# Moving one unit's spatial gates into the other unit's convolution, and finishing the last image group on VectorE with a third storing queue

## The chip, the cores and the metric

The kernel runs on one core of a Trainium2 chip. The time is the device time of one execution in microseconds (us); lower is better. All times below are us unless marked ns. Five engines work side by side: TensorE (PE, with its weight loads as PEld), VectorE (DVE), ScalarE (ACT), GpSimd (POOL) and SyncE (SP), which here only issues transfers. They are ordered by semaphores that the program sets and waits for.

## The reference, cut to what matters

The input holds 16 images of 32 channels and 32 x 32 pixels. A first block mixes 16 expert kernels per image into one 3x3 convolution, and gates its result twice, by channel and by pixel. A second block is a quantised residual block of two 3x3 convolutions.

```python
# first block
w = einsum('be,eoihw->boihw', softmax(router(mean(x))), experts)
out = conv3x3(x, w)                        # per image
out = out * sigmoid(mlp(mean(out over pixels)))        # channel gate
sp = concat([mean(out over channels), max(out over channels)])
out = out * sigmoid(bn(conv7x7(sp, sa_w)))             # spatial gate
x = out + x
# second block
out = pact(bn(conv3x3(x, quant(w1))), a1)
out = pact(bn(conv3x3(out, quant(w2))), a2)
y = clip(round(round(out / s3) * s3 + round(x / s3) * s3 ...))
```

## The kernel before, in words

The 16 images are two *units* (u = 0, 1) of eight images. A unit has four *groups* r = 0..3; a group is a tile of 128 partitions by 512 pixels. Each unit passes three convolutions: kind 0 (the mixed one, `first_product`, L748), kind 1 (`second_product`, L760) and kind 2 (`third_product`, L772). `tap_products(kind, u, n)` issues the 16 products of one of nine taps. TensorE's program runs them in the order (0, 0), (0, 1), (1, 0), (2, 0), (1, 1), (2, 1), written as (kind, unit); between them stand the small steps of the gates. All orders are written out by hand, one list per engine, and each engine works its list strictly in order.

The steps of one unit between its first and its second convolution are these:

- `empty_first(u, r)`: the group leaves its PSUM bank for `conv`, with its channel sums; r = 0, 2 by ScalarE (L374), r = 1, 3 by VectorE (L583).
- `chan_hidden`, `chan_gate`: two tiny products (L817, L822), ScalarE's activations (L379, L384) and VectorE's `chan_gate` (L588, L589). Then ScalarE scales the four groups, `chan_scale` (L399).
- `turn_pixels(u, r)`: four transposes of a group to pixels by channels (L834), into one of two banks, `turn_ps`. VectorE reduces them to mean and maximum, `pixel_stats` (L596). A turn waits until the group two before it has been reduced.
- `spatial_conv(u)`: six products with a band matrix into `misc_ps` (L847).
- `spatial_gate(u)`: ScalarE's exponential (L404), VectorE's addition and reciprocals (L601, L605).
- `gate_widen(u, r)` on ScalarE (L411) and `spread_gates(u, r)` on TensorE (L860): the gate is spread to all channels in a PSUM bank, `gate_bank`.
- `apply_gate` on VectorE (L610) multiplies the group; `add_x` adds the input, r = 0, 1 on GpSimd (L317), r = 2, 3 on VectorE (L615). The result is `y`, which the second convolution of the unit reads (`wait_y`).

`keep_warm` (L866) issues products of zeros that nobody reads. In unit 0 the gate banks are the four `conv_ps` banks of the first convolution, so each spread waits until unit 1's first convolution has left its bank.

At the end of a unit `quantise(2, u, r)` takes a bank to `levels` (ScalarE L422 for r = 0, 2; VectorE L628 for r = 1, 3), VectorE makes `ratio` (L645) and `total` (L651), and ScalarE's `finish` (L427) writes the group to `conv`. Four stores of 64 KB carry a group out: two issued by SP (L266), two by GpSimd (L341), each queue in the order of the groups. The last convolution (2, 1) runs its last four taps first for rows 0, 1 and then for rows 2, 3.

## Time and profile before

| | |
|---|---|
| median of 3 runs | 104.24 (104.23 to 104.73) |
| profiled execution | 104.3 |
| its span, first to last instruction | 102.4 |
| PE busy in the span | 86.1 (84%) |
| DVE, ACT, POOL busy | 56.7, 39.1, 26.3 |
| mean granted TensorE clock | 0.95 |

The profiled execution's time holds 1.9 more than the span, ahead of the first and behind the last instruction. The rows further down come from this one execution; their first column is the time since the span's start. A matmul group's busy time is the time from its first start to its last modelled end, so a busy PE is not a PE at its peak.

### The profile page before, as it was taken

To read this page: it belongs to the slowest core of one execution; us is meant where nothing else is said; L and a number is where in the kernel's file an instruction comes from. 1 tells how busy PE (TensorE), PEld (TensorE's weight loads), DVE (VectorE), ACT (ScalarE), POOL (GpSimd) and SP (SyncE) were. 2 spreads that over 40 slices of the span, in tenths; PEclk is the share of its full clock that TensorE was granted. 3 is DMA by queue.
4 is the path that set the end of the run, shared out by engine and by line. 5 is a ranking of instruction groups with operands and counts; after the bars stand their busy time and mean duration, and the time that the engine had idled before them with its cause. 6 is when DMAs were issued, how large, how long until landed. Compare 5 with 4: busy or idle time off the path is not lost.

```text
span 102.4 us, 4288 instructions
## 1 busy us (share of the span) xinstructions
PE 86.1 (84%) x1931; PEld 50.3 (49%) x1931; DVE 56.7 (55%) x144; ACT 39.1 (38%) x93; POOL 26.3 (26%) x52
## 2 busy tenths in 40 slices
PE   5999999899979999979959999994989997976000
PEld 2334349367435546536635565773547853931000
DVE  1166465988056667556893902697398017068800
ACT  3245210981067400358940006911764125037310
POOL 1062300100000610003655000257908702003570
PEclk9999999999999999999999999999999999995555
DMA  2997223223321233200000000000006620001652
GB/s 51 362 421 315 97 98 83 103 92 109 102 88 55 81 99 109 87 15 0 0 6 0 6 0 6 0 6 0 6 6 176 168 78 0 6 0 29 183 136 69
DMA packets 4129, 8.32 MB, mean 81 GB/s; under 512 B 784, under 2 KB 1552, under 8 KB 4112
## 3 DMA queue, kind: packets, MB, share of 16 engines
q1 hardware_dynamic: 3312, 6.82, 19.3%
q0 software_dynamic: 512, 1.05, 4.1%
q8 instruction: 15, 0.25, 1.0%
q10 hardware_dynamic: 288, 0.20, 0.7%
q14 instruction: 2, 0.02, 0.0%
HBM read 5.96 MB, written 2.10 MB: 79 GB/s over the span
## 4 chain that ended last, share of the span: by engine, by line
PE 74%; ACT 7%; DVE 6%; issue 6%; POOL 1%; POOLq 0%
PE conv_ps L748 19%; PE conv_ps L866 12%; PE conv_ps L760 10%; PE trio_ps L760 8%; PE conv_ps L772 8%; PE trio_ps L834 4%; PE misc_ps L847 3%; PE trio_ps L727 3%; PE conv_ps L860 2%; ACT levels L422 2%; ACT conv L427 2%; PE trio_ps L860 1%; POOL out L341 1%; PE misc_ps L760 1%; PE trio_ps L866 1%
## 5 line engine op out<-in xcount | busy, mean ns | idle before, releaser
L748 PE MATMUL conv_ps<-xa,mixed 32*32 32x496 f32 (+3 forms) x576 | 19.4, 580 | 0.4 <-ACT mixed L370 0.4
L866 PE MATMUL conv_ps<-idle 128*128 128x512 f16 x60 | 17.3, 437 | 1.2 <-DVE idle L487 1.2
L748 PEld LDWEIGHTS conv_ps<-xa,mixed 32*32 32x32 f32 x576 | 10.2, 104 | 7.1 <-issue 3.5
L772 PE MATMUL conv_ps<-qa,w_mat 32*32 32x496 f16 (+3 forms) x576 | 11.1, 383 | 2.7 <-issue 2.1
L596 DVE TENSOR_REDUCE stats<-trio_ps 128x16 f32<-128x512 f32 x16 | 9.9, 685 | 4.2 <-PE trio_ps L834 4.2
L341 POOL DMA_DIRECT2D out<-conv x16 | 8.3, 523 | 13.0 <-ACT conv L427 13.0
L760 PE MATMUL conv_ps<-y,w_int 32*32 32x496 f32 (+3 forms) x288 | 10.0, 580 | 1.3 <-issue 1.3
L760 PE MATMUL trio_ps<-y,w_int 32*32 32x496 f32 (+3 forms) x216 | 10.5, 580 | 0.7 <-issue 0.7
L772 PEld LDWEIGHTS conv_ps<-qa,w_mat 32*32 32x32 f16 x576 | 8.0, 90 | 5.5 <-issue 4.5
L866 PEld LDWEIGHTS conv_ps<-idle 128*128 128x128 f16 x60 | 6.1, 110 | 9.3 <-issue 4.5
L760 PE MATMUL misc_ps<-y,w_int 32*32 32x496 f32 (+3 forms) x72 | 10.4, 580 | 0.0
L628 DVE TENSOR_SCALAR levels<-conv_ps,bn_scale,bn_bias 128x512 uint8<-128x512 f32 x6 | 4.8, 808 | 8.9 <-PE conv_ps L772 6.8
L317 POOL TENSOR_TENSOR y<-conv,xb 128x512 f32<-128x512 f32 x4 | 5.5, 1392 | 12.9 <-DVE conv L610 12.9
L760 PEld LDWEIGHTS trio_ps<-y,w_int 32*32 32x32 f32 x216 | 5.8, 103 | 3.5 <-issue 2.4
L374 ACT ACTIVATE conv<-conv_ps 128x512 f32<-128x512 f32 x4 | 2.3, 592 | 13.2 <-PE conv_ps L748 13.2
L427 ACT ACTIVATE conv<-total,out_step 128x512 f32<-128x512 uint8 x8 | 5.3, 713 | 5.4 <-DVE total L651 5.4
L541 DVE COPY mixed<-trio_ps 32x64 f32<-32x64 f32 (+2 forms) x24 | 6.8, 285 | 0.8
L370 ACT ACTIVATE mixed<-trio_ps 32x64 f32<-32x64 f32 x24 | 5.1, 214 | 5.2 <-PE trio_ps L727 4.7
L760 PEld LDWEIGHTS conv_ps<-y,w_int 32*32 32x32 f32 x288 | 4.4, 103 | 5.1 <-issue 4.2
L422 ACT ACTIVATE levels<-conv_ps,bn_bias,bn_scale 128x512 uint8<-128x512 f32 x6 | 4.4, 767 | 5.2 <-PE conv_ps L772 5.2
L322 POOL TENSOR_SCALAR xb<-y,out_ninv 128x512 f32<-128x512 f32 x8 | 5.4, 692 | 2.8 <-DVE y L615 2.8
L493 DVE TENSOR_REDUCE x_half<-xa 128x1 f32<-128x512 f32 x4 | 2.7, 687 | 4.7 <-DMA xa<-in_x 4.7
(122 smaller groups left out, 106.5 us busy)
## 6 DMA issues: line engine op xcount, KB each, us to landing
xa<-in_x SPq DMA_DIRECT2D x4, 512.0 KB, 5.5
xb<-in_x SPq DMA_DIRECT2D x8, 256.0 KB, 3.1
out<-conv SPq DMA_DIRECT2D x16, 64.0 KB, 2.2
out<-conv POOLq DMA_DIRECT2D x16, 64.0 KB, 2.2
ex<-in_experts SPq DMA_DIRECT2D x1, 576.0 KB, 7.7
band<-in_band_rows SPq DMA_DIRECT2D x1, 384.0 KB, 3.0
w_raw<-in_w_rows SPq DMA_DIRECT2D x2, 144.0 KB
w_cols<-in_w_turned SPq DMA_DIRECT2D x2, 144.0 KB
```

What stands on the lines that cost most here:

```text
L317: nc.gpsimd.tensor_tensor(y_inner(u, r), conv[:, u, r, :], xb[:, u, r, :], ALU.add).then_inc(y_pool, 1)
L322: nc.gpsimd.tensor_scalar(xb[:, u, r, :], y_inner(u, r), out_ninv[:, 0:1], MAGIC, ALU.mult, ALU.add)\
L341: pool.dma_start(out_b[u, r, 1, s], conv[quad(2 + s), u, r, :]).then_inc(low_done, 16)
L370: nc.scalar.activation(dst, src, ACT.Copy).then_inc(mixed_act, 1)
L422: nc.scalar.activation(dst, bank(kind, u, i), ACT.Relu, scale=bn_scale[:, kind - 1:kind], bias=bn_bias[:, kind - 1:kind]).then_inc(emptied ...
L427: nc.scalar.activation(conv[:, u, r, :], total[:, u, r, :], ACT.Copy, scale=out_step[:, 0:1]).then_inc(res_ok, 1)
L541: nc.vector.tensor_copy(dst, src).then_inc(mixed_dve, 1)
L596: ins = nc.vector.tensor_reduce(dst, pixels, AX.X, op)
L748: return nc.tensor.matmul(dst, mixed[quad(row), u, a, b, s::2], src[:, rows + top:rows + low, left + b - 1:right + b - 1], start=start, st ...
L760: return nc.tensor.matmul(dst, w_int[quad(row), 0, C * (3 * a + b):C * (3 * a + b + 1)], src[:, a + top:a + low, left + b - 1:right + b - ...
L772: return nc.tensor.matmul(dst, w2_mat[quad(row), term, C * (3 * a + b):C * (3 * a + b + 1)], src[:, rows + top:rows + low, left + b - 1:ri ...
L866: nc.tensor.matmul(ps, idle[:, 0:P], idle[:, :], start=True, stop=True)
```

## The change

Nothing is computed differently. The steps of unit 0's spatial gate stand elsewhere in the lists, and the last group of unit 1 takes another way out.

```diff
         def gate_bank(u, r):
+            if u == 0:
+                return trio_ps[:, HALF * r:HALF * (r + 1)] if r < 3 else conv_ps[3][:, :]
             return bank(1, u, r)
...
                 for r in range(Q):
-                    sp.wait_ge(res_ok, Q * u + r + 1)
+                    if (u, r) == (1, 3):
+                        sp.wait_ge(last_ok, 1)
+                    else:
+                        sp.wait_ge(res_ok, Q * u + r + 1)
...
                 for r in range(Q):
+                    if (u, r) == (1, 3):
+                        continue
                     pool.wait_ge(res_ok, Q * u + r + 1)
...
             quantise(2, 1, 0)
-            finish(1, 0)
-            finish(1, 1)
             quantise(2, 1, 2)
-            finish(1, 2)
-            finish(1, 3)
+            for r in range(Q - 1):
+                finish(1, r)
+            act.wait_ge(last_ok, 1)
+            for s in range(2):
+                act.dma_start(out_b[1, 3, 1, s], conv[quad(2 + s), 1, 3, :]).then_inc(side_done, 16)
...
                     apply_gate(u, r)
-                    if (u, r) == (0, 0):
+                    if (u, r) == (0, 2):
                         chan_gate(1)
...
+                if u:
+                    dve.wait_ge(total_ok, Q * UNITS)
+                    nc.vector.tensor_scalar(conv[:, 1, 3, :], total[:, 1, 3, :], out_step[:, 0:1], None, ALU.mult).then_inc(last_ok, 1)
...
                 if Q * u + r >= 2:
                     pe.wait_ge(stats_ok, Q * u + r - 1)
+                    if u and r < 2:
+                        pe.wait_ge(gated, r + 1)
...
                 if u == 0:
-                    pe.wait_ge(*emptied(0, 1, r))
+                    if r == 2:
+                        pe.wait_ge(w2_int_ok, 1)
+                    if r == 3:
+                        pe.wait_ge(*emptied(0, 1, 3))
...
             for n in range(TAPS):
                 tap_products(0, 1, n)
-                if n == 2:
+                if n == 1:
                     turn_pixels(0, 0)
                     turn_pixels(0, 1)
-                if n == 5:
+                if n == 3:
                     turn_pixels(0, 2)
                     turn_pixels(0, 3)
-            pe.wait_ge(w2_int_ok, 1)
-            spatial_conv(0)
+                if n == 5:
+                    spatial_conv(0)
+            for r in range(3):
+                spread_gates(0, r)
             chan_hidden(1)
-            keep_warm(4, gate_ps[:, :])
-            for r in range(Q):
-                spread_gates(0, r)
-                if r == 0:
-                    chan_gate(1)
-                keep_warm(1, gate_ps[:, :])
+            spread_gates(0, 3)
+            chan_gate(1)
+            keep_warm(4, early)
             turn_pixels(1, 0)
             turn_pixels(1, 1)
-            keep_warm(2, gate_ps[:, :])
+            keep_warm(3, early)
             for n in range(TAPS):
                 tap_products(1, 0, n)
-                if n == 2:
+                if n == 1:
                     turn_pixels(1, 2)
                     turn_pixels(1, 3)
-                if n == 5:
+                if n == 4:
                     spatial_conv(1)
```

TensorE's list around the end of unit 1's first convolution was this before (L748 its products, L847 the spatial convolution, L817 and L822 the channel gate, L866 idle products, L860 the spread gates):

```order
L748 MATMUL conv_ps<-xa,mixed 32x15x31 x8
L847 MATMUL misc_ps<-stats,band 128x64 x2
L847 MATMUL misc_ps<-stats,band 128x56 x4
L817 MATMUL misc_ps<-c_sum,params_sb 8x4
L866 MATMUL trio_ps<-idle 128x512 x4
L860 MATMUL conv_ps<-params_sb,gate_wide 128x128 x4
L822 MATMUL misc_ps<-c_hid,params_sb 128x4
L866 MATMUL trio_ps<-idle 128x512
L860 MATMUL conv_ps<-params_sb,gate_wide 128x128 x4
```

In the changed kernel it reads as follows (L862 the spatial convolution, L760 the products of unit 1's first convolution, L878 the spread gates, L829 and L834 the channel gate, L884 idle products):

```order
L862 MATMUL misc_ps<-stats,band 128x64 x2
L862 MATMUL misc_ps<-stats,band 128x56 x4
L760 MATMUL conv_ps<-xa,mixed 32x16x31 x16
L760 MATMUL conv_ps<-xa,mixed 32x15x31 x8
L760 MATMUL conv_ps<-xa,mixed 32x16x31 x16
L760 MATMUL conv_ps<-xa,mixed 32x15x31 x8
L878 MATMUL trio_ps<-params_sb,gate_wide 128x128 x12
L829 MATMUL misc_ps<-c_sum,params_sb 8x4
L878 MATMUL conv_ps<-params_sb,gate_wide 128x128 x4
L834 MATMUL misc_ps<-c_hid,params_sb 128x4
L884 MATMUL conv_ps<-idle 128x512 x4
```

The spatial convolution stands ahead of the last three taps, and three of the four spread gates follow these taps directly, in banks that the convolution does not use.

VectorE's list over the same steps before, from the statistics of unit 0 (L596) to its first `add_x` (L615):

```order
L596 TENSOR_REDUCE stats<-trio_ps 128x4x2x2 x8
L583 TENSOR_SCALAR conv,c_sum<-conv_ps 128x512 x2
L601 TENSOR_SCALAR s_exp<-s_exp 128x64
L605 RECIPROCAL gate_px<-s_exp 128x4x2x4 x2
L610 TENSOR_TENSOR conv<-conv,conv_ps 128x512
L588 TENSOR_SCALAR c_exp<-c_exp 128x4
L589 RECIPROCAL c_gate<-c_exp 128x4
L610 TENSOR_TENSOR conv<-conv,conv_ps 128x512 x2
L615 TENSOR_TENSOR y<-conv,xb 128x512
```

And in the changed kernel (L605 is the statistics, L592 the evacuations, L619 `apply_gate`, L597 and L598 `chan_gate`):

```order
L605 TENSOR_REDUCE stats<-trio_ps 128x4x2x2 x8
L610 TENSOR_SCALAR s_exp<-s_exp 128x64
L614 RECIPROCAL gate_px<-s_exp 128x4x2x4 x2
L592 TENSOR_SCALAR conv,c_sum<-conv_ps 128x512 x2
L619 TENSOR_TENSOR conv<-conv,trio_ps 128x512 x3
L597 TENSOR_SCALAR c_exp<-c_exp 128x4
L598 RECIPROCAL c_gate<-c_exp 128x4
L624 TENSOR_TENSOR y<-conv,xb 128x512
```

The gate's arithmetic stands ahead of the evacuations, and the channel gate of unit 1 behind three gates instead of one.

ScalarE's list ends like this before (L422 `quantise`, L416 the copy that feeds the last convolution, L427 `finish`):

```order
L416 ACTIVATE qa<-levels 128x512
L422 ACTIVATE levels<-conv_ps,bn_bias,bn_scale 128x512
L427 ACTIVATE conv<-total,out_step 128x512 x2
L422 ACTIVATE levels<-conv_ps,bn_bias,bn_scale 128x512
L427 ACTIVATE conv<-total,out_step 128x512 x2
```

And in the changed kernel (L424, L430 and L435 are the same three, L484 the stores):

```order
L424 ACTIVATE qa<-levels 128x512
L430 ACTIVATE levels<-conv_ps,bn_bias,bn_scale 128x512 x2
L435 ACTIVATE conv<-total,out_step 128x512 x3
L484 DMA out<-conv 32x512 x2
```

Both quantisings now stand ahead of every `finish` of unit 1, the fourth `finish` has gone to the end of VectorE's list, and ScalarE issues two stores.

## Rows read from the trace of the kernel before

**Rows 1.** Chain of waits in order of time: start, length, engine, tile, line.
```profile
42.76 1.49 PE misc_ps L847 x12
...
45.54 0.64 ACT gate_wide L411
...
46.23 0.66 PE conv_ps L860 x4
...
50.99 1.33 issue
```

**Rows 2.** Timeline, 30 to 45: start, length, engine, line, operation, count, idle before.
```profile
30.93 3.36 PE L748 MATMUL conv_ps<-xa,mixed 32*32 32x512 f32 x96
...
31.85 2.56 ACT L399 ACTIVATE conv<-conv,c_gate 128x512 f32<-128x512 f32 x4 [0.45 <-DVE c_gate L589]
...
33.81 0.35 DVE L579 TENSOR_SCALAR band<-band 128x384 f32<-128x384 f32 x1
...
34.23 1.10 PE L834 MATMUL trio_ps<-params_sb,conv 128*128 128x128 f32 x8
34.92 2.49 DVE L596 TENSOR_REDUCE stats<-trio_ps 128x16 f32<-128x512 f32 x4 [0.76 <-PE trio_ps L834]
...
43.41 0.69 DVE L583 TENSOR_SCALAR_CACHE_REDUCE conv<-conv_ps 128x512 f32<-128x512 f32 x1
```

**Rows 3.** Timeline, 46 to 52, unit 0's gates and adds.
```profile
46.92 0.69 DVE L610 TENSOR_TENSOR conv<-conv,conv_ps 128x512 f32<-128x512 f32 x1 [1.41 <-PE conv_ps L860]
...
47.62 0.17 DVE L588 TENSOR_SCALAR c_exp<-c_exp 128x4 f32<-128x4 f32 x1
47.75 2.52 POOL L317 TENSOR_TENSOR y<-conv,xb 128x512 f32<-128x512 f32 x2 [11.40 <-DVE conv L610]
...
49.64 1.18 DVE L615 TENSOR_TENSOR y<-conv,xb 128x512 f32<-128x512 f32 x1
...
51.52 0.69 DVE L615 TENSOR_TENSOR y<-conv,xb 128x512 f32<-128x512 f32 x1
```

**Rows 4.** Timeline, 5 to 6, VectorE and GpSimd.
```profile
5.65 0.36 DVE L509 TENSOR_SCALAR npar<-params_sb 128x2 f32<-128x2 f32 x1
...
5.65 0.35 POOL L307 MEMSET y<- 128x256 f32 x1 [4.83 <-DVE bn_var L504]
```

**Rows 5.** Busy time by stretch: length, busy and count of each engine, PEclk, DMA.
```profile
88.87:92.28 3.41, 2.73 (x111) 1.74 (x96) 1.63 (x4) 0.78 (x1) 0.00 (x0) 1.00 0.00 0
92.29:93.90 1.61, 1.57 (x37) 0.36 (x16) 1.22 (x3) 0.96 (x2) 0.00 (x0) 0.50 0.04 10
```

**Rows 6.** Timeline, 88 to 98, the last convolution and the last groups.
```profile
88.75 1.84 PE L772 MATMUL conv_ps<-qa,w_mat 32*32 32x465 f16 x57
91.26 2.60 PE L772 MATMUL conv_ps<-qa,w_mat 32*32 32x496 f16 x64 [0.68 <-issue]
...
92.22 1.29 DVE L651 TENSOR_TENSOR total<-ratio,xb 128x512 uint8<-128x512 f32 x2
...
92.94 1.33 ACT L427 ACTIVATE conv<-total,out_step 128x512 f32<-128x512 uint8 x2 [1.55 <-DVE total L651]
...
93.96 0.81 DVE L628 TENSOR_SCALAR levels<-conv_ps,bn_scale,bn_bias 128x512 uint8<-128x512 f32 x1 [0.45 <-PE conv_ps L772]
94.18 0.76 ACT L422 ACTIVATE levels<-conv_ps,bn_bias,bn_scale 128x512 uint8<-128x512 f32 x1
94.97 0.88 DVE L645 TENSOR_SCALAR ratio<-levels,out_ratio 128x512 f32<-128x512 uint8 x2 [0.20 <-ACT levels L422]
95.77 1.29 DVE L651 TENSOR_TENSOR total<-ratio,xb 128x512 uint8<-128x512 f32 x2
96.49 1.33 ACT L427 ACTIVATE conv<-total,out_step 128x512 f32<-128x512 uint8 x2 [1.55 <-DVE total L651]
```

**Rows 7.** All stores of the kernel: ns minimum, median, maximum; first and last start.
```profile
L266 SPq DMA_DIRECT2D out<-conv x16: 315/423/1617, 76.4 to 98.5; - x16
L341 POOL DMA_DIRECT2D out<-conv x16: 496/496/755, 76.6 to 99.0; - x16
```

More of the change, by code:

```diff
@@ L163, in build @@
         halo_ok = sem("halo_ok")
-        out_done, low_done = sem("out_done"), sem("low_done")
+        out_done, low_done, side_done, last_ok = sem("out_done"), sem("low_done"), sem("side_done"), sem("last_ok")
         idle_ok, border_ok, zero_wgt, prep_ok = sem("idle_ok"), sem("border_ok"), sem("zero_wgt"), sem("prep_ok")
@@ L267, in _ @@
             sp.wait_ge(out_done, 16 * UNITS * Q * 2)
-            sp.wait_ge(low_done, 16 * UNITS * Q * 2)
+            sp.wait_ge(low_done, 16 * (UNITS * Q - 1) * 2)
+            sp.wait_ge(side_done, 16 * 2)
         @block.gpsimd
@@ L443, in _ @@
             chan_scale(0)
+            spatial_gate(0)
+            for r in range(3):
+                gate_widen(0, r)
             for r in (0, 2):
                 empty_first(1, r)
-            spatial_gate(0)
-            gate_widen(0, 0)
+            gate_widen(0, 3)
             chan_hidden(1)
-            gate_widen(0, 1)
             chan_gate(1)
-            gate_widen(0, 2)
-            gate_widen(0, 3)
             chan_scale(1)
@@ L683, in _ @@
                 pixel_stats(0, r)
+            spatial_gate(0)
             empty_first(1, 1)
             empty_first(1, 3)
-            spatial_gate(0)
             gates(0)
@@ L889, in _ @@
                 tap_products(0, 1, n)
-                if n == 2:
+                if n == 1:
                     turn_pixels(0, 0)
                     turn_pixels(0, 1)
-                if n == 5:
+                if n == 3:
                     turn_pixels(0, 2)
                     turn_pixels(0, 3)
-            pe.wait_ge(w2_int_ok, 1)
-            spatial_conv(0)
+                if n == 5:
+                    spatial_conv(0)
+            for r in range(3):
+                spread_gates(0, r)
             chan_hidden(1)
-            keep_warm(4, gate_ps[:, :])
-            for r in range(Q):
-                spread_gates(0, r)
-                if r == 0:
-                    chan_gate(1)
-                keep_warm(1, gate_ps[:, :])
+            spread_gates(0, 3)
+            chan_gate(1)
+            keep_warm(4, early)
             turn_pixels(1, 0)
             turn_pixels(1, 1)
-            keep_warm(2, gate_ps[:, :])
+            keep_warm(3, early)
             for n in range(TAPS):
                 tap_products(1, 0, n)
-                if n == 2:
+                if n == 1:
                     turn_pixels(1, 2)
                     turn_pixels(1, 3)
-                if n == 5:
+                if n == 4:
                     spatial_conv(1)
```

## The prediction

> **What bounds the kernel now.** I read the chain of waits first. Through the middle it is TensorE nearly all the way, with one real hole: between unit 1's first convolution, which ends at 42.76, and the start of unit 0's quantised convolution at 52.32, TensorE has little to do but carry unit 0's gates. The spatial convolution takes 1.49, ScalarE widens the first gate from 45.54, and the hole closes with 1.33 of waiting [rows 1]. The timeline says what that wait is for. VectorE's `add_x` on the third group starts at 49.64 and needs 1.18 where its like needs 0.69, because GpSimd's two adds fill 47.75 to 50.27 [rows 3]; the fourth group's gate and add follow, then the products. So the stretch is bound by VectorE and GpSimd behind a late gate.
>
> The second place is the end. VectorE and ScalarE finish the last groups in turns: ScalarE runs `finish` 0 and 1 of unit 1 until 94.27 and quantises row 2 only then (94.18), so VectorE's ratio starts at 94.97, its totals run from 95.77 to 97.06, and the last `finish` ends at 97.82 [rows 6]. Two queues then store: SP's last issue begins at 98.5 and GpSimd's at 99.0 [rows 7].
>
> **The gates, step by step.** The six products of the spatial convolution and unit 0's turns move up into unit 1's first convolution. A tap costs 3.36/3 = 1.12, a pair of turns about 1.02 [rows 2]. From 30.93, two taps bring TensorE to 33.17, when the first two channel-scaled groups are ready (31.85 plus 0.64 each). VectorE is busy with the band until 34.16 and then takes 2.49 for two groups, to 36.65 [rows 2]. TensorE turns group 2 at 36.4; its statistics follow 0.69 after the start of the turns, as before, and all are done at 39.57. TensorE reaches the spatial convolution at about 39.6. I count 0.1 of waiting there. The convolution then ends at 42.76 + 1.49 + 0.1 = 44.35; call this D. The gate chain on ScalarE and VectorE (in before 44.25 to 46.18 for the first group) now lies beside the last three taps, 3.3 long, and costs nothing. Without that cover it would be 1.9.
>
> From D two evacuations run on each engine. VectorE's second ends at 44.10 in before, 1.34 after the convolution [rows 1, 2]. So the first gate is applied at D+1.36, against 46.92 - 42.76 = 4.16 in before [rows 3]. GpSimd's first add begins 0.83 after the start of that apply (47.75 against 46.92), each takes 1.26, so they fill D+2.19 to D+4.71. VectorE's third-group add then waits for GpSimd and ends 0.55 behind it, as in before (50.82 against 50.27): D+5.26. From there to the products it was 52.32 - 50.82 = 1.50, which gives D+6.76 = 51.1. **Gain 1.2.** Group 3's gate bank is a convolution bank that only VectorE's second evacuation frees, early enough. The two new waits on `gated` stand ahead of unit 1's turns, which wait for the channel scaling anyway. Behind them only these turns and three idle products are queued. The products of unit 1's spatial convolution come one tap earlier too, beside taps; before, they hid as well, so that is worth nothing. TensorE's later stalls that the profile puts down to issue alone (0.68 in the last convolution [rows 6]) I leave as they are, its list being almost as long.
>
> **The tail, step by step.** Times are those of before, to be shifted by the gain above. ScalarE quantises row 2 as soon as the products end, with VectorE at 93.96 instead of at 94.18. VectorE's own quantising of row 3 ends at 94.77 and becomes the bound, so the ratio starts 0.2 to 0.24 earlier. Totals end at 96.82. VectorE finishes row 3 itself. That operation (bytes to float, one scale) is nearest to the ratio, 0.88/2 = 0.44 [rows 6], with 0.1 to hear its own semaphore: 97.4, against 97.82. But ScalarE's `finish` 0 and 1 now run behind its second quantising, to 95.3 and 95.9 instead of 93.66 and 94.27, and SP must issue eight stores in a row. SP takes 0.42 for one [rows 7]; eight from 95.3 with a little between them put the start of its last at 98.3 to 98.5, hardly earlier than before. GpSimd has six instead of eight at 0.50: five of them after 95.3 and a short start put its last at about 98.0, 1.0 earlier. ScalarE's two begin at 97.4 and, at SP's 0.42, end by 98.3. So the end gains nothing if SP's last store sets it, 1.0 if GpSimd's does. In before, GpSimd's was last; in the new order SP's is. I take the middle, **0.5**.
>
> A rule of the Trainium skill speaks against the third queue: DMA: Bandwidth & Descriptors, "Issuing engines are not separate DMA queues", says that transfers from every engine run on the same 16 DMA engines, and that issuing from more of them saves issue time alone. Taken strictly the tail's gain would be near nothing; it is the third rival.
>
> **Sum.** The profiled execution took 104.3, 0.06 above the median. 104.3 - 1.2 - 0.5 = 102.6, against the median's scale **102.5**.
>
> **Rivals.**
> *VectorE's small step is locked out.* `chan_gate(1)` on VectorE (L588) now stands behind three gates, beside GpSimd's adds. ScalarE widens group 3 after its evacuations, which I let end with VectorE's less a little (D+1.3), for 0.64 [rows 1], so until about D+1.95; from the transposes to L588 it takes 47.62 - 46.23 = 1.39 [rows 1, 3], so L588 arrives at D+3.4, within 0.1 of the end of GpSimd's first add (D+3.45). A small scaling did wait once: L509 took 0.36 and ended as GpSimd's fill did [rows 4], where L588 takes 0.17 [rows 3]. If it misses the gap it waits until D+4.71, the gate is done at D+5.08, two scalings of 0.64 give D+6.36, then half a pair of turns (0.51) and three idle products, which I put at 0.6, on TensorE: D+7.5 instead of D+6.76. Time 102.5 + 0.75 = 103.3. Against it: a queued VectorE step may slip in between two GpSimd steps, as L509 did ahead of GpSimd's next fill. A rule of the Trainium skill bears on this, SBUF — State Buffer, "Who interferes with whom": VectorE and GpSimd share a port pair, and whichever instruction comes first holds it to its end. By it the order of arrival alone decides between 102.5 and 103.3; the trace agrees in that 1.18 stood for 0.69.
>
> *The clock falls later.* The granted clock is 1.00 (2.4 GHz) until 92.28 and 0.50 (1.2 GHz) from there on, in the last products, and before it fell TensorE had stalled 0.68 [rows 5, 6]. At full clock 57 such products took 1.84, so 64 about 2.07, against 2.60. In before that was worth nothing, as ScalarE was busy until 94.18. Now VectorE could start row 3 when its totals end, at 92.22 + 1.29 = 93.51 instead of 93.96: 0.45 to 0.6 better, 102.0. It happens if the fall stays at its time while the work moves 1.2 forward.
>
> *The stores hold the end.* Sixteen transfers in 3.6 instead of two bursts of eight; if the bytes bound it, the tail gains nothing: 103.0. One SP store took 1.62 instead of 0.42 [rows 7]; such a stall in the row of eight puts SP's end 0.7 behind GpSimd's old one: 103.8.
>
> *Slower: the clock falls earlier.* If it falls before the last convolution's second part, products cost twice. By the 57 in 1.84 one product costs 0.032 at full clock and so twice that at half; 53 more of them at half would eat the 1.7. At 0.032 each these lie 1.7, with the stall 2.4, ahead of the present fall: it would have to come by about 89.9 on the old time. For it: three idle products are fewer around the gates, and the hole's filling is only shifted. Against it: TensorE gets denser there, as the hole shrinks from 9.6 to 6.8. Time 104.9 or more.
>
> **Chances.** Forecast 0.40; locked out 0.25; clock later 0.20; stores 0.10; clock earlier 0.05. The range must leave out no more than 0.2: it runs from 101.7 (clock later, with GpSimd's last store setting the end) to 103.6 (locked out with a tail of nearly nothing). A difference of under 0.5% (0.5) can't be told from no change. Slower 0.05, same 0.04 (locked out and a stalled store together), faster 0.91.
>
> **What would show it.** In the changed profile: products of the quantised convolution start near 51.1, 6.8 behind the end of unit 1's first convolution (right), or near 51.9 with L588's step over 1 long (locked out). TensorE should show no idle time over 0.2 ahead of unit 0's spatial convolution; if the statistics are late there, the first step is wrong. From the end of the last products to VectorE's last `finish` it should be 3.5 (93.86 to 97.4); SP's eight issues should follow each other without a gap over 0.5. If SP's last store begins over 1 later than VectorE's end, the queue is the bound. If the granted clock falls after the last products, the second rival holds.

## The result and the profile after

The changed kernel takes **101.05 us** (100.98 to 101.11), beside 104.23 for the kernel before in the same comparison: ratio 0.970 [0.964, 0.977]. It is faster, as forecast, but by 3.2 instead of 1.7, and so below the forecast range of 101.7 to 103.6. Two later comparisons, after_again and after_third, with other executions of both kernels, gave 0.975 [0.969, 0.981] and 0.976 [0.971, 0.980], which is 2.6 and 2.5 and lies within the first interval. So part of the first 3.2 is likely chance, and the change itself is still worth some 0.8 more than the forecast had. All ratios are of fast executions alone, and the trace kept of after_again is of a slow one.

The profiled execution took 101.02 with a span of 98.88 (before 104.3 and 102.44). Lines have moved. From before to after: the products of the first convolution (kind 0) from L748 to L760, those of the second (kind 1) from L760 to L772, those of the third from L772 to L784; the spatial convolution from L847 to L862, `gate_widen` from L411 to L419, `chan_gate` from L588 to L597, the apply from L610 to L619, `add_x` from L615 to L624, GpSimd's add from L317 to L323, the quantisings from L628 and L422 to L637 and L430, ScalarE's `finish` from L427 to L435. L671 is VectorE's new `finish`, L484 are ScalarE's stores.

Chain of waits after, over the stretch of [rows 1] (start, length, engine, tile, line):
```profile
39.11 1.54 PE misc_ps L862 x12
40.66 3.22 PE conv_ps L760 x88
43.87 1.25 ACT conv L382 x4
...
50.49 2.31 PE conv_ps L772 x62
```
The spatial convolution stands between taps; 3.22 of them run after it. Nothing of 1.33 without a cause is left ahead of the quantised convolution, which starts 6.62 behind the end of the first one (43.87), where it was 9.56.

Timeline after, from 39 to 51, answering to [rows 3] (start, busy, engine, line, operation, idle before it and who ended it):
```profile
39.11 1.54 PE L862 MATMUL misc_ps<-stats,band 128*128 128x64 f32 x12
...
41.96 1.67 ACT L419 ACTIVATE gate_wide<-gate_px 128x512 f32<-128x512 f32 x3 [0.86 <-DVE gate_px L614]
...
45.12 1.88 DVE L619 TENSOR_TENSOR conv<-conv,trio_ps 128x512 f32<-128x512 f32 x3
...
45.95 2.50 POOL L323 TENSOR_TENSOR y<-conv,xb 128x512 f32<-128x512 f32 x2 [10.22 <-DVE conv L619]
...
47.08 0.17 DVE L597 TENSOR_SCALAR c_exp<-c_exp 128x4 f32<-128x4 f32 x1
...
47.38 1.61 DVE L624 TENSOR_TENSOR y<-conv,xb 128x512 f32<-128x512 f32 x1
...
49.69 0.69 DVE L624 TENSOR_TENSOR y<-conv,xb 128x512 f32<-128x512 f32 x1
```
Three of the four gates are wide by 43.6, before the convolution ends: ScalarE's list now has the exponential and three `gate_widen` ahead of its two evacuations of unit 1. VectorE's small step (0.17) gets through, 0.1 before GpSimd's second add begins; `add_x` behind it does not, and needs 1.61 instead of 0.69.

Busy time by stretch after, as in [rows 5] (busy time and count of PE, PEld, DVE, ACT, POOL; PEclk, DMA share, GB/s):
```profile
87.00:90.75 3.75, 3.00 (x111) 1.62 (x90) 2.53 (x5) 0.78 (x1) 0.00 (x0) 1.00 0.02 4
...
92.96:98.90 5.94, 0.00 (x0) 0.00 (x0) 1.31 (x3) 0.72 (x1) 2.44 (x6) 0.50 0.59 177
```
The last products run at a granted clock of 1.00 (2.4 GHz) to their end; it falls to 0.50 (1.2 GHz) when no product is left.

Timeline after, 88 to 95, answering to [rows 6]:
```profile
88.18 0.78 ACT L430 ACTIVATE levels<-conv_ps,bn_bias,bn_scale 128x512 uint8<-128x512 f32 x1 [4.56 <-PE conv_ps L784]
...
88.90 1.86 PE L784 MATMUL conv_ps<-qa,w_mat 32*32 32x465 f16 x60 [0.75 <-issue]
...
90.80 0.78 ACT L430 ACTIVATE levels<-conv_ps,bn_bias,bn_scale 128x512 uint8<-128x512 f32 x1 [1.84 <-PE conv_ps L784]
90.99 0.81 DVE L637 TENSOR_SCALAR levels<-conv_ps,bn_scale,bn_bias 128x512 uint8<-128x512 f32 x1
91.47 1.32 ACT L435 ACTIVATE conv<-total,out_step 128x512 f32<-128x512 uint8 x2
91.71 0.87 DVE L654 TENSOR_SCALAR ratio<-levels,out_ratio 128x512 f32<-128x512 uint8 x2
...
93.82 0.49 DVE L671 TENSOR_SCALAR conv<-total,out_step 128x512 f32<-128x512 uint8 x1
94.34 0.89 ACTq L484 DMA_DIRECT2D out<-conv  x2
```
The last 60 products take 1.86, against 2.60 for 64 before. The products end at 90.75, 2.57 behind the first quantising of this convolution (88.18). VectorE starts its last quantising as its totals end, with no wait; its `finish` takes 0.49.

The stores of the last groups after, answering to [rows 7] (ns minimum, median, maximum; first and last start):
```profile
L271 SPq DMA_DIRECT2D out<-conv x8: 314/422/441, 92.2 to 95.4; - x8
L349 POOL DMA_DIRECT2D out<-conv x6: 496/496/498, 92.5 to 94.9; - x6
L484 ACTq DMA_DIRECT2D out<-conv x2: 414/429/444, 94.3 to 94.8; - x2
...
DMA to landing us min/median/max: 1.6/2.4/3.1
```
SP's last issue begins 1.1 behind the last `finish` (94.31) and is now the last of the three queues.

### The profile page after: what moved, and what is told of

Read it like the earlier page. It is cut to its first block, busy times and chain, and to the rows that moved or that the text cites. A ratio compares the mean times of both kernels' runs of the same rounds, so it can differ in the third digit from the quotient of the medians.

```text
span 98.9 us, 4279 instructions
## 1 busy us (share of the span) xinstructions
PE 83.7 (85%) x1928; PEld 49.2 (50%) x1928; DVE 57.1 (58%) x145; ACT 38.7 (39%) x92; POOL 25.2 (25%) x50
## 4 chain that ended last, share of the span: by engine, by line
PE 70%; DMA 7%; ACT 6%; issue 5%; DVE 4%; POOL 2%; SPq 1%; POOLq 0%; DVEq 0%
PE conv_ps L760 20%; PE conv_ps L784 10%; PE conv_ps L772 10%; PE trio_ps L772 7%; DMA xa<-in_x 7%; PE conv_ps L884 5%; PE trio_ps L849 4%; PE misc_ps L772 3%; PE misc_ps L862 3%; PE trio_ps L739 3%; POOL out L349 2%; PE trio_ps L878 1%; DVE conv L592 1%; ACT conv L382 1%; SPq L245 1%
## 5 line engine op out<-in xcount | busy, mean ns | idle before, releaser
L760 PE MATMUL conv_ps<-xa,mixed 32*32 32x496 f32 (+3 forms) x576 | 19.6, 581 | 0.4 <-ACT mixed L378 0.4
L884 PE MATMUL conv_ps<-idle 128*128 128x512 f16 x67 | 17.8, 407 | 1.2 <-DVE idle L496 1.2
L760 PEld LDWEIGHTS conv_ps<-xa,mixed 32*32 32x32 f32 x576 | 9.9, 104 | 6.7 <-issue 3.2
L784 PE MATMUL conv_ps<-qa,w_mat 32*32 32x496 f16 (+3 forms) x576 | 10.4, 372 | 2.3 <-issue 2.3
L772 PE MATMUL misc_ps<-y,w_int 32*32 32x496 f32 (+3 forms) x72 | 10.3, 578 | 0.7 <-issue 0.7
L884 PEld LDWEIGHTS conv_ps<-idle 128*128 128x128 f16 x67 | 6.4, 103 | 8.7 <-issue 2.7
L605 DVE TENSOR_REDUCE stats<-trio_ps 128x16 f32<-128x512 f32 x16 | 9.9, 684 | 1.3 <-PE trio_ps L849 1.3
L784 PEld LDWEIGHTS conv_ps<-qa,w_mat 32*32 32x32 f16 x576 | 7.9, 88 | 4.8 <-issue 3.9
L772 PE MATMUL trio_ps<-y,w_int 32*32 32x496 f32 (+3 forms) x216 | 10.3, 580 | 0.0
L349 POOL DMA_DIRECT2D out<-conv x14 | 7.1, 517 | 12.3 <-ACT conv L435 12.3
L772 PE MATMUL conv_ps<-y,w_int 32*32 32x496 f32 (+3 forms) x288 | 10.0, 580 | 0.3 <-issue 0.3
L637 DVE TENSOR_SCALAR levels<-conv_ps,bn_scale,bn_bias 128x512 uint8<-128x512 f32 x6 | 4.8, 806 | 9.2 <-PE conv_ps L784 6.1
L323 POOL TENSOR_TENSOR y<-conv,xb 128x512 f32<-128x512 f32 x4 | 5.5, 1389 | 11.8 <-DVE conv L619 11.8
L430 ACT ACTIVATE levels<-conv_ps,bn_bias,bn_scale 128x512 uint8<-128x512 f32 x6 | 4.4, 774 | 7.5 <-PE conv_ps L784 6.7
L772 PEld LDWEIGHTS conv_ps<-y,w_int 32*32 32x32 f32 x288 | 4.6, 103 | 3.8 <-issue 3.0
L412 ACT ACTIVATE s_exp<-misc_ps,npar 128x64 f32<-128x64 f32 x2 | 0.8, 404 | 13.8 <-PE misc_ps L862 13.8
L772 PEld LDWEIGHTS trio_ps<-y,w_int 32*32 32x32 f32 x216 | 5.3, 103 | 1.2
L435 ACT ACTIVATE conv<-total,out_step 128x512 f32<-128x512 uint8 x7 | 4.7, 713 | 2.8 <-DVE total L660 2.8
L407 ACT ACTIVATE conv<-conv,c_gate 128x512 f32<-128x512 f32 x8 | 5.1, 710 | 0.9 <-DVE c_gate L598 0.9
```

The source lines that it names most:

```text
L323: nc.gpsimd.tensor_tensor(y_inner(u, r), conv[:, u, r, :], xb[:, u, r, :], ALU.add).then_inc(y_pool, 1)
L349: pool.dma_start(out_b[u, r, 1, s], conv[quad(2 + s), u, r, :]).then_inc(low_done, 16)
L407: nc.scalar.activation(conv[:, u, r, :], conv[:, u, r, :], ACT.Copy, scale=c_gate[:, u, r:r + 1])\
L605: ins = nc.vector.tensor_reduce(dst, pixels, AX.X, op)
L637: nc.vector.tensor_scalar(dst, bank(kind, u, i), bn_scale[:, kind - 1:kind], bn_bias[:, kind - 1:kind], ALU.mult, ALU.add).then_inc(emptie ...
L760: return nc.tensor.matmul(dst, mixed[quad(row), u, a, b, s::2], src[:, rows + top:rows + low, left + b - 1:right + b - 1], start=start, st ...
```

## The experiments

Every trace was cut at the same five marks, so that each stage of the span stands by itself: *start*, to the first product of unit 0's first convolution; *gates*, to the first quantised product of unit 0; *middle*, to the first quantising of the last convolution; *groups*, to the end of the last `finish`; *stores*, to the end of the span. All in us.

| kernel | start | gates | middle | groups | stores | span |
|---|---|---|---|---|---|---|
| before | 18.89 | 33.43 | 38.29 | 7.21 | 4.62 | 102.44 |
| after | 18.44 | 32.05 | 37.69 | 6.13 | 4.57 | 98.88 |
| after_third | 18.75 | 32.04 | 38.13 | 6.41 | 4.57 | 99.90 |
| gates_only | 18.86 | 32.05 | 38.11 | 7.21 | 4.57 | 100.80 |
| tail_only | 18.59 | 33.25 | 38.35 | 6.14 | 3.77 | 100.10 |
| gates_order | 18.74 | 32.05 | 38.68 | 6.37 | 4.60 | 100.44 |
| two_queues | 18.82 | 32.06 | 38.58 | 6.13 | 4.71 | 100.30 |
| gates_3q | 18.50 | 32.06 | 37.73 | 7.21 | 3.81 | 99.31 |
| one_add | 18.55 | 31.71 | 38.30 | 6.13 | 4.27 | 98.96 |

*Start* holds nothing that the change touches, and *middle* only unit 1's turns and spatial convolution, one tap earlier. They gave 0.45 + 0.60 of the first difference of spans (3.56). In the repetition after_third they give 0.14 + 0.16, and the rest is 2.24, against 2.51. *Middle* went from 37.69 to 38.68 in kernels whose lists are the same there. The start differs already in the opening row of idle products, in which no list was changed. Timeline of before, its first row on TensorE, and then of after:
```profile
1.18 9.27 PE L866 MATMUL conv_ps<-idle 128*128 128x512 f16 x29 [1.18 <-DVE idle L487]
```
```profile
1.18 7.91 PE L884 MATMUL conv_ps<-idle 128*128 128x512 f16 x29 [1.18 <-DVE idle L496]
```
The same 29 products took 9.27 and 7.91, so that in before they still held TensorE when the first real product came. In before one starts every 0.43 until 7.26 and every 0.22 from there; in after the pace changes at 4.40. That alone does not set *start*: in gates_order the pace changes at 4.35, and *start* is 18.74.

**The two halves.** gates_only is the change without its tail, tail_only the tail on the kernel before.
```diff
 # gates_only, against the changed kernel: ScalarE's order of before,
 # no finish on VectorE, stores by SP and GpSimd
+            finish(1, 0)
+            finish(1, 1)
             quantise(2, 1, 2)
-            for r in range(Q - 1):
-                finish(1, r)
-            act.wait_ge(last_ok, 1)
+            finish(1, 2)
+            finish(1, 3)
```


> The moved gates alone, with the end of the kernel before. Theory A (the two parts add, and the 1.1 that the changed kernel won at its start and in its middle, where the change does nothing, is chance of the executions): 1.3 under before, unit 0's quantised convolution starting 6.6 to 6.8 behind the end of unit 1's first convolution. Theory B (that 1.1 comes with the moved gates, for instance through other places of TensorE's stalls): 2.2 to 2.4 under before.

> The new end alone, with the gates of before. Theory A: 0.5 to 1.1 under before, the more the later the granted clock falls. Theory B has no more for it than that: 0.5 to 1.1. If the stores bind the end by their bytes: within 0.3 of before.

Measured: gates_only 102.74 against 103.96, ratio 0.9875 [0.985, 0.990], 1.3 less; tail_only 102.94, 0.9902 [0.987, 0.993], 1.0 less. The gates' share is about what the prediction gave it (1.2); the tail's is twice as large (0.5).

**The tail's parts.** gates_order adds ScalarE's order alone to gates_only, two_queues is the whole change without the third queue, gates_3q is gates_only with the third queue alone.
```diff
 # gates_order, against gates_only
-            finish(1, 0)
-            finish(1, 1)
             quantise(2, 1, 2)
-            finish(1, 2)
-            finish(1, 3)
+            for r in range(Q):
+                finish(1, r)
 # gates_3q, against gates_only (GpSimd leaves out (1, 3))
+            act.wait_ge(res_ok, Q * UNITS)
+            for s in range(2):
+                act.dma_start(out_b[1, 3, 1, s], conv[quad(2 + s), 1, 3, :]).then_inc(side_done, 16)
```


> The moved gates, and of the new end only ScalarE's order (both quantisings ahead of every finish); ScalarE finishes the last group and SP and GpSimd store it. If it is the order that wins at the end, and not VectorE's finish or the third queue: 0.5 to 0.8 under the moved gates alone. If ScalarE's four finishes in a row bind: the last finish ends no earlier, and it is the same as the moved gates alone within 0.2.

> The whole change but for the third queue: VectorE finishes the last group, GpSimd stores its lower half in place of ScalarE. If issuing binds the end: GpSimd's last store begins 1.0 later than in the changed kernel and the time is 0.5 to 0.9 above it. If the 16 DMA engines bind by bytes, the third queue is worth nothing: within 0.2 of the changed kernel.

> The moved gates with the old order and ScalarE's own finish, but the last group's lower half stored by ScalarE's queue instead of GpSimd's. If the third queue wins by leaving GpSimd done early, so that the program's closing takes 0.7 behind the last landing instead of 1.25: 0.5 to 0.9 under the moved gates alone, whatever the stores themselves do. If it wins only together with the bunched stores, or not at all: within 0.2 of the moved gates alone.

Measured: gates_order 101.96, 0.979 [0.976, 0.983]; two_queues 101.87, 0.980 [0.977, 0.983]; gates_3q 102.37 against 104.04, 0.983 [0.978, 0.988]. So the order alone is worth 0.8 (0.0081 of 104), VectorE's `finish` by itself nothing that the time shows, though it takes 0.24 off *groups*, and the third queue on gates_only some 0.5, with intervals that overlap (0.985 to 0.988), so that the times alone do not show it. The order's 0.8 is seen in *groups*, 7.21 to 6.37. Timeline of gates_only in the last groups:
```profile
89.47 1.86 PE L773 MATMUL conv_ps<-qa,w_mat 32*32 32x465 f16 x60 [0.49 <-issue]
...
91.34 1.34 ACT L429 ACTIVATE conv<-total,out_step 128x512 f32<-128x512 uint8 x2 [1.55 <-DVE total L652]
...
92.58 0.76 ACT L424 ACTIVATE levels<-conv_ps,bn_bias,bn_scale 128x512 uint8<-128x512 f32 x1
93.38 0.88 DVE L646 TENSOR_SCALAR ratio<-levels,out_ratio 128x512 f32<-128x512 uint8 x2 [0.75 <-ACT levels L424]
```
Products end at 91.33; ScalarE is busy with `finish` 0 and 1 until 92.6 and quantises only then, and VectorE's ratio waits 0.75 for it. In gates_order:
```profile
92.09 0.78 ACT L424 ACTIVATE levels<-conv_ps,bn_bias,bn_scale 128x512 uint8<-128x512 f32 x1 [1.85 <-PE conv_ps L771]
92.28 0.81 DVE L627 TENSOR_SCALAR levels<-conv_ps,bn_scale,bn_bias 128x512 uint8<-128x512 f32 x1
```
ScalarE quantises as the products end (92.05), and VectorE 0.2 later, when its totals are done.

Where the third queue's part comes from, the last lines of the program show. In gates_only, GpSimd's drain in the program's closing (count, ns minimum, median, maximum, start) and SP's branch behind its waits for all stores:
```profile
L69 POOLq DRAIN  x1: 3034/3034/3034, 97.2 to 97.2; - x1
L69 SPq COMPARE_BRANCH  x1: 33/33/33, 99.6 to 99.6; - x1
```
The same in gates_3q:
```profile
L69 POOLq DRAIN  x1: 3333/3333/3333, 95.6 to 95.6; - x1
L69 SPq COMPARE_BRANCH  x1: 33/33/33, 98.9 to 98.9; - x1
```
With two queues the last store to land is GpSimd's, at 99.53, and SP goes on at 99.6; but GpSimd's drain lasts until 100.23, and the span ends at 100.80, 1.27 behind the last landing. With the third queue GpSimd's last store lands at 98.31, ahead of SP's (98.91); its drain is over at 98.92, and the span ends 0.40 behind the last landing. In all eighteen traces the drain ends 0.61 to 0.71 behind the landing of GpSimd's own last store; the span ends 1.27 to 1.29 behind the last landing of all with two queues, and 0.40 to 0.84 behind it with three.

The changed kernel hardly profits. In after the last landing comes 3.90 behind the last `finish`, in two_queues 3.42, and so *stores* is 4.57 against 4.71: the third queue is worth 0.14 there.

**When the products end.** If the old order hides the products' end and the new one waits for it, later products must cost the new order alone. Idle products, which nothing reads, stand ahead of the products of rows 2 and 3: in the changed kernel (late_rows, late_rows7) and in gates_only (gates_late, gates_late7).
```diff
+                if rows == (2, 3):
+                    keep_warm(3, gate_ps[:, :])   # 7 in late_rows7, gates_late7
```


> The changed kernel with three idle products (0.65) ahead of the last products of rows 2 and 3, as if the clock had halved there. If in the new order VectorE and ScalarE wait for these products: the last finish 0.4 to 0.7 later, time 0.4 to 0.7 above the changed kernel. If the products have slack: unchanged within 0.2.

> The same three idle products in the kernel with the moved gates and the old end. If ScalarE's early finishes hide the products' end there: within 0.2 of the moved gates alone. If the end waits for the products in either order: 0.4 to 0.7 above them.

> The changed kernel with seven idle products (1.5) instead of three ahead of the last products of rows 2 and 3; three went by inside TensorE's stall there. The products should now end about 3.4 behind the first quantising of the last convolution, as at half clock, instead of 2.6. If VectorE and ScalarE wait for them in the new order: the last finish comes 6.7 to 7.0 behind that quantising instead of 6.1, time 0.6 to 0.9 above the changed kernel. If they have slack: 6.1.

> The same seven idle products in the kernel with the moved gates and the old end. If ScalarE's two finishes hide the products' end there: the last finish stays 7.2 behind the first quantising, time as with the moved gates alone (1.3 under before). If not: 7.8 and 0.6 above.

Measured with 3: 101.66, 0.978 [0.974, 0.983], and 102.67, 0.987 [0.983, 0.990]. This told nothing: the three vanished in an issue stall of TensorE at that place, and the products ended 2.60 behind the first quantising, as without them. With 7 they did not: late_rows7 took 102.83, 0.985 [0.980, 0.991], gates_late7 102.21, 0.983 [0.979, 0.987]; by the times, the new order now has no lead. Timeline of late_rows7, from the first quantising on:
```profile
89.19 0.78 ACT L430 ACTIVATE levels<-conv_ps,bn_bias,bn_scale 128x512 uint8<-128x512 f32 x1 [4.60 <-PE conv_ps L784]
...
90.71 1.88 PE L784 MATMUL conv_ps<-qa,w_mat 32*32 32x496 f16 x64
...
92.70 0.81 DVE L637 TENSOR_SCALAR levels<-conv_ps,bn_scale,bn_bias 128x512 uint8<-128x512 f32 x1 [0.62 <-PE conv_ps L784]
...
95.60 0.49 DVE L671 TENSOR_SCALAR conv<-total,out_step 128x512 f32<-128x512 uint8 x1
```
and of gates_late7:
```profile
88.61 0.78 ACT L424 ACTIVATE levels<-conv_ps,bn_bias,bn_scale 128x512 uint8<-128x512 f32 x1 [4.59 <-PE conv_ps L773]
...
90.13 1.89 PE L773 MATMUL conv_ps<-qa,w_mat 32*32 32x496 f16 x64
...
92.18 0.76 ACT L424 ACTIVATE levels<-conv_ps,bn_bias,bn_scale 128x512 uint8<-128x512 f32 x1
...
94.49 1.33 ACT L429 ACTIVATE conv<-total,out_step 128x512 f32<-128x512 uint8 x2 [1.55 <-DVE total L652]
```
In both the products end 3.40 behind the first quantising. *Groups* is 6.90 in the new order, 0.77 more than in the changed kernel, and 7.21 in the old one, unchanged. The trace of after_again shows the same without added products: its granted clock fell at 91.03, the products ended 3.55 behind the first quantising, and *groups* is 7.00. With the new order, VectorE's `finish` and ScalarE's other three, *groups* is 6.13 wherever the products end up to 2.60 behind (gates_order, without that `finish`, 6.37), and about 3.5 more than the products' end where they end later.

**The lock-out.** Does VectorE's small step wait for GpSimd's add, if it comes behind its start? An extra VectorE reduction, which nothing reads, delays it.
```diff
                         # ahead of chan_gate(1); 192 columns in late_step, HALF in late_step2
+                        nc.vector.tensor_reduce(x_half[:, 0, 0:1], xa[:, 0, 0:192], AX.X, ALU.add)
```


> The changed kernel with a small reduction (0.3) on VectorE ahead of unit 1's channel gate, so that the gate's small scaling comes behind the start of GpSimd's second add. If that scaling is locked out until GpSimd's add ends: it takes 1.0 or more instead of 0.17, and unit 0's quantised convolution starts 0.6 to 0.8 later (7.3 behind the end of unit 1's first convolution instead of 6.6). If it isn't: it takes 0.17 and the convolution starts at most 0.2 later.

> The changed kernel with an extra VectorE reduction of 512 columns (an unused result, some 0.69 us by the rows of that size) ahead of chan_gate(1), so that the small scaling step begins well inside GpSimd's second add instead of at its start. Locked out (the rival of the prediction): the small step lasts 0.8 us or more, and the quantised convolution starts 0.6 us or more later against unit 1's first evacuation, 7.2 or more instead of 6.63. Not locked out: the small step lasts 0.15 to 0.25 us and the start moves by 0.4 us or less, to at most 7.0. The time by itself tells little at this size: 101.0 to 102.5 in either case.

Measured: late_step 101.35, 0.974 [0.970, 0.978]; late_step2 102.59 and 104.03, two executions. Timeline of late_step, where the step began 0.01 behind the second add (47.25) and was not held up:
```profile
46.02 2.51 POOL L323 TENSOR_TENSOR y<-conv,xb 128x512 f32<-128x512 f32 x2 [10.22 <-DVE conv L619]
46.99 0.34 DVE L630 TENSOR_REDUCE x_half<-xa 128x1 f32<-128x192 f32 x1
47.26 0.16 DVE L597 TENSOR_SCALAR c_exp<-c_exp 128x4 f32<-128x4 f32 x1
```
and of late_step2:
```profile
46.32 2.49 POOL L323 TENSOR_TENSOR y<-conv,xb 128x512 f32<-128x512 f32 x2 [10.22 <-DVE conv L619]
...
47.29 0.68 DVE L630 TENSOR_REDUCE x_half<-xa 128x1 f32<-128x512 f32 x1
47.88 0.95 DVE L597 TENSOR_SCALAR c_exp<-c_exp 128x4 f32<-128x4 f32 x1
```
At 47.88, 0.33 into the second add, the step takes 0.95 instead of 0.17 and ends 0.03 behind the add. The second convolution of unit 0 starts 7.49 behind unit 1's first evacuation, instead of 6.63. In between stand ScalarE's first scaling (49.08), unit 1's turns (49.86 to 51.13) and the three idle products (to 51.78), in an unbroken chain. So the rival's mechanism is real. Where it begins lies between 0.01 and 0.33 behind the add's start; the changed kernel's step comes 0.10 ahead of it.

**Without GpSimd's second add.** one_add gives unit 0's second group to VectorE, behind `chan_gate(1)`; one_add_again repeats it beside the changed kernel, after_third.
```diff
-        def y_by_pool(r):
-            return r < 2
+        def y_by_pool(u, r):
+            return r < 1 + u
...
                         chan_gate(1)
-                    if not y_by_pool(r):
+                        add_x(0, 1)
+                    if not y_by_pool(u, r) and (u, r) != (0, 1):
                         add_x(u, r)
```


> The changed kernel with only the first group's add of unit 0 on GpSimd, the other three on VectorE, so that VectorE no longer waits 0.9 for GpSimd's second add. If that wait bounds the gates: each add on VectorE takes 0.69, unit 0's quantised convolution starts 0.3 earlier (6.3 behind the end of unit 1's first convolution), time 0.3 under the changed kernel. If VectorE's added work costs as much: same within 0.1.

> one_add once more, beside the changed kernel on the same chip: if the step behind GpSimd's second add is worth what one_add's trace showed (quantised convolution 0.34 us earlier against unit 1's first evacuation), it is 0.2 to 0.5 us under after_third; if it was chance, within 0.15 us of it. The start against the first evacuation should be 6.30 again, not 6.63.

> The changed kernel, unaltered, a third time. If 0.6 to 1.0 us of the first difference of 3.2 us was chance (instruction-issue stalls of TensorE ahead of the change, and when the clock rose), the difference is 2.3 to 2.7 us, a ratio of 0.974 to 0.978. If the change itself is worth all of it, 3.0 us or more, a ratio of 0.971 or less.

> The changed kernel once more, beside the others. If the parts add (moved gates 1.3, ScalarE's order 0.8, VectorE's finish 0.2, third queue 0.5): 2.7 to 3.1 under before. If the first comparison was lucky: 2.3 under it.

Measured: one_add 100.83, 0.969 [0.966, 0.972], and again 101.37, 0.971 [0.965, 0.976]; after_third 101.84, after_again 101.87. Timeline of one_add:
```profile
47.19 0.17 DVE L597 TENSOR_SCALAR c_exp<-c_exp 128x4 f32<-128x4 f32 x1
...
47.49 1.28 DVE L624 TENSOR_TENSOR y<-conv,xb 128x512 f32<-128x512 f32 x2
```
Two adds of 0.68 on VectorE now take less than one behind GpSimd's (1.61), *gates* is 0.34 shorter in both runs, and on the same chip it is 0.47 under after_third, with intervals that overlap (0.971 to 0.976). By its two comparisons this is the best version that was run.

**GpSimd as a finisher.** pool_finish is one_add with `finish` 0 and 1 on GpSimd, ahead of its stores.
```diff
+                    for r in range(2):
+                        pool.wait_ge(total_ok, Q + r + 1)
+                        nc.gpsimd.tensor_scalar(conv[:, 1, r, :], total[:, 1, r, :], out_step[:, 0:1], None, ALU.mult).then_inc(early_ok, 1)
```


> one_add with rows 0 and 1 of the last lower half's image groups finished by GpSimd as soon as their totals stand, instead of by ScalarE after the last quantising; ScalarE finishes row 2 alone. Theory A, the stores are what the end waits for (their queues, or the bytes they move): rows 0 and 1 reach the queues some 0.5 to 0.9 us earlier and the end comes 0.3 to 0.5 us earlier than one_add's. Theory B, the last finish and the chain behind it set the end: within 0.2 us of one_add, since VectorE's last finish is where it was. Theory C, GpSimd's multiplications slow VectorE's totals or come late themselves (over 1 us each): 0.2 us or more later than one_add.

Measured: 103.85, 0.995 [0.992, 0.998], 2.5 above one_add_again. Timeline:
```profile
91.27 3.63 POOL L348 TENSOR_SCALAR conv<-total,out_step 128x512 f32<-128x512 uint8 x2 [7.62 <-DVE total L668]
...
92.57 1.73 DVE L662 TENSOR_SCALAR ratio<-levels,out_ratio 128x512 f32<-128x512 uint8 x2
```
Theory C: the two take 1.92 and 1.71, against 0.71 on ScalarE, and VectorE's ratios beside them 0.90 each instead of 0.48. Whether earlier stores would end the kernel sooner it could not tell, since they came later.

## Why the prediction was off

**Gates: right, 1.2 forecast, 1.3 measured.** Taken from the mark, the details hold: against a start that lies 0.45 earlier, the first convolution was to end at 44.35 - 0.45 = 43.90 and ended at 43.87; from there to the products 6.76 was forecast, and 6.62 came. TensorE goes from the turns (to 39.10) straight into the spatial convolution (39.11).

**Locked out: did not happen.** L597 stands 0.10 ahead of GpSimd's second add in after and in after_third alike; the prediction had put it within 0.1 of that point and left the side open. The price was right too: the convolution was to start 7.5 behind the end of unit 1's first convolution, and in late_step2 it starts 7.48 behind it. The Trainium skill, SBUF — State Buffer, "Who interferes with whom", says that the instruction that comes first holds the shared port pair to its end. The steps of 0.95 at 0.33 behind the add's start and of 0.17 at 0.10 ahead of it agree; that of 0.16 at 0.01 behind it does not, unless the two starts are recorded less exactly than that. In pool_finish VectorE's second ratio (93.40 to 94.30) lies wholly inside GpSimd's multiplication (93.19 to 94.90): there it was slowed, and not held to the end.

**Tail: this step failed.** The sum had 0.5; the comparisons give 1.0 on the kernel before and 1.2 to 1.3 on top of the gates (0.9875 to 0.975). One term was too small, and of a second the size stays open.

*The order, "0.2 to 0.24 earlier", measured 0.8.* That number was the distance from the products' end (93.86) to ScalarE's late quantising in one trace, where the clock had fallen 1.57 before the products ended, so that they ended 3.25 behind the first quantising. At full clock they end 2.23 behind it where TensorE stalled for 0.38 ahead of them (tail_only), 2.57 with 0.75 (after) and 2.85 with 1.02 (pool_finish). In the old order this was invisible: *groups* is 7.21 with the products' end at 2.31 (gates_only), 3.25 (before) and 3.40 (gates_late7), because ScalarE's two `finish` steps last longer. The new order takes off that cover, and so the end of the products counts. The forecast put the last `finish` 6.8 behind the first quantising (97.4 - 90.61); late_rows7, with products as late as 3.40, has 6.90, and after, with 2.57, has 6.13. That is the rival *the clock falls later*, which had 0.20 and a price of 0.45 to 0.6, where 0.66 came. Its condition, that the work moves 1.2 forward, was not needed: in tail_only the gates stay where they were, and the products still end ahead of the clock's fall (92.42 and 92.78). From the products' end to the last `finish` 3.5 was forecast, and 3.56 came (90.75 to 94.31): the step's length was right, its starting point was not. Where the products end earlier still, VectorE's own row sets the end: 3.83 in two_queues, with *groups* at 6.13 again. In after_third TensorE stalled for 1.02 instead of 0.75 and the clock fell at 91.54, just ahead of the products' end at 91.88; *groups* is 6.41 instead of 6.13.

*The third queue, taken as a part of "the middle" between 0 and 1.0.* That SP's store would be the last was right: it begins 1.1 behind the last `finish`, by the prediction's own sign the bound, and its eight issues had no gap over 0.5 between them. But the prediction stopped at the issue of the last store and left out the closing behind it. In the old kernel GpSimd's drain lasts until 0.7 behind the last landing, and the third queue takes it off the end. On the old order that is worth 0.76 of *stores* (gates_3q), in the whole change 0.14. The Trainium skill's rule (DMA: Bandwidth & Descriptors, "Issuing engines are not separate DMA queues") is borne out for the transfers, which a third queue did not speed up: SP's last store landed 2.69 behind its issue in gates_3q and 2.16 in gates_only. Taken as "near nothing" for the whole tail it failed, since most of the tail's gain comes from the order.

**What is chance.** Some 0.6 to 0.7 of the first 3.2 is likely to lie outside the change, by the two repetitions and by *start* and *middle* above. The stages *gates*, *groups* and *stores* together are 45.26 in before, 43.83 in gates_only, 43.02 in gates_order, 42.90 in two_queues and 42.75 in after: 1.43 for the gates, 0.81 for the order, 0.12 for VectorE's `finish`, 0.15 for the third queue, in all 2.51, as in the repetitions. By the times it is 1.3 + 0.8 + 0.5, with VectorE's `finish` at nothing; but the third queue's 0.5 is a difference within the intervals (0.980 to 0.975 on top of the new order).

**Open.** Why the third queue is worth so little in the whole change is not shown. *Stores* is 4.57 there, although tail_only and gates_3q have 3.8 with the same three queues. The closing is short in all of them (in after 0.67 behind the last landing), but the last store of SP took 2.82 from its issue to its landing, in tail_only 2.09. With three queues it took 2.5 to 3.2 in all other traces, with two 2.0 to 2.5. The denser row of finishes does not do that by itself, since gates_order and two_queues have it too, with 2.25 and 2.02. What makes tail_only differ, no run here settles.

## What to carry to other kernels

Before pricing a reordering, ask which cover it removes, and whether the time that the cover hid is typical: here one trace showed the products' end at half clock, and nothing in the old kernel depended on it. Read the end of a kernel to its last line, past the last store's issue, since one engine's closing can outlast everything else, as GpSimd's drain did here (0.70 behind the last landing in gates_only). And where two starts lie 0.1 apart, a lock-out is one small edit away: a step 0.1 later still got through, one 0.4 later cost 0.86. Taking the second of two GpSimd adds from its path took 0.34 off the stage in both traces.

## What the runs showed of the hardware

- GpSimd's drain ended 0.61 to 0.71 behind the landing of GpSimd's own last store in all eighteen traces. The span ended 1.27 to 1.29 behind the last landing with two queues, 0.40 to 0.84 with three.
- A multiplication of 128x512 bytes to float took GpSimd 1.71 to 1.92, ScalarE 0.71, VectorE 0.49; beside GpSimd's, VectorE's multiplications of the same shape went from 0.48 to 0.90.
- The same 29 idle products at the start took 9.27 and 7.91 in two executions, as their pace went from 0.43 to 0.22 at 7.26 in one and at 4.40 in the other.
- Issue stalls of 0.4 to 1.9 in the half-precision products change from execution to execution. In late_rows three added idle products took 0.82 in such a place, and the products ended 2.60 behind the first quantising, as without them.
